# A two-layer adaLN kernel: linear features on GpSimd, projections two tiles ahead, the first norm in halves

## The chip, the cores and the metric

The kernel runs on one core of a Trainium2 chip. The metric is device time in microseconds of one execution. PE is TensorE (PEld its weight loads), DVE is VectorE, ACT is ScalarE, POOL is GpSimd, SP is SyncE, which only issues DMAs here. All data is float32.

## The reference, cut to what matters

Two batches of 1024 tokens with 128 channels pass through two layers. Each layer is attention and a feed-forward part, each behind a layer norm whose scale, shift and gate come from a small conditioning vector.

```python
mod = (silu(L0_c) @ L0_wmod)                    # sa, ca, ga, sb, cb, gb
h = layernorm(x) * (1 + ca) + sa
x = x + ga * L0_attn(h)                         # linear attention, 8 heads of 16, second-order Taylor features
h = layernorm(x) * (1 + cb) + sb
x = x + gb * L0_ffn(h)                          # 8 experts, top 2 by softmax
...
x = x + ga * L1_attn(h)                         # 16 heads of 8, only the 34 queries of largest |q| attend
x = x + gb * L1_ffn(h)                          # 8 experts, top 1
```

In L0's attention h is rms-normalised, projected to q, k and v, and each q and k is replaced by its features: one, the 16 values themselves (the linear features), and all products of two of them. The state is the sum over tokens of features of k times v.

## The kernel before, in words

Tokens are in tiles of 128 (TB = 8 tiles per batch), and blocks of 512 (NBLK = 2). The work is cut into stages A to I, each once for batch 0 and once for batch 1: A is norm, projection, features and state of layer 0's attention; B reads the state out, projects and adds the residual; C is the second norm and the router; D the eight experts (16 steps of block and expert); E norm, q, k, v of layer 1; F picks the 34 queries on DVE; G gathers, scores, softmax and output; H norm and router; I the experts.

What sets the order of instructions: each engine's stages are Python generators that yield a place between 0 and 1. The table TIMES (L65) gives for every stage the planned moments of evenly spaced places, BEHIND (L76) shifts ACT and DVE against it, and class Timetable merges the stages of one engine by these moments. PE's list (`lead`) is made first and its delays hold for the other engines; a stage waits there for the end of those in BEFORE (L87). So the numbers in TIMES have no meaning as time on the chip, only as an order. PSUM's eight banks are in rings (L165): T (two banks) for transposes, M (two banks) for projections, attention output, logits and others, U, gate, up, down with one each.

Stage A of batch 0, by engine:
- SP loads c, x of both batches, the down weights and the router's weights, then waits for all constants (L1639) and loads everything else.
- POOL makes constants (L1133 to L1165): ones, identity, iotas, and at the end four memsets, state9, wpad, dbiasg and ebg.
- DVE's norm (L1262): bn_stats and bn_aggr of eight tiles, variance, then after ACT's square root the reciprocal, the shift and four of the eight normalised tiles xn; ACT makes the other four (L855). Then DVE does columns and gate_columns of both layers, prepare (gamma into wqkv) and folds (L1246), which multiplies the output projection and the experts' down weights and biases with the gates.
- PE does the modulation matmuls (L434), turns xn (L425), the gates of layer 0 (L443), then the sums of squares of all eight tiles (L468), ACT the root (L893), DVE three steps to the reciprocal (L1294).
- Then the loop over tiles t. PE: project(t + 1) (L475), wait for the features of t, state matmuls (L492, L497), transposes of the ten feature chunks in groups of four, four and two (L503, L422). ACT: heads(t + 1) (L897), four copies out of the projection's PSUM with the rms factor: ext (L904), its continuation (L905), the linear features into `rest` (L907) and v (L908); then it copies the turned features out of PSUM (L920). DVE: three products of ext with rotated ext (L1308, L1309, L1311). Buffers of ext, feat and v have NF = 2 slots, and ACT waits for the transposes of tile t - 2 before it writes.

Stage A of batch 1 runs beside stage B and C of batch 0, and its end beside D of batch 0.

## Time and profile before

| what | us |
|---|---|
| three runs, median | 391.67 |
| lowest, highest | 390.98, 394.87 |
| the profiled execution's own time | 390.99 |
| its span, first to last instruction | 389.0 |
| PE, DVE, ACT, POOL busy in the span | 322.8, 262.6, 201.3, 22.6 |

The profile is of one execution. Its span is the time between its first and last instruction; about 2 us of the execution's time lie around it. A row of a timeline gives start, duration, engine, line, operation, output<-inputs, shape, count, and in brackets the idle time of the engine ahead of it with what ended that. PE's granted clock is given as a share of 2.4 GHz.

### The profile page before, as it was taken

The numbers are of one execution on the slowest core, as the hardware profiler recorded it, in microseconds if no ns is written. First come the engines' busy times: TensorE is split into PE (matmuls) and PEld (weight loads), VectorE is DVE, ScalarE is ACT, GpSimd is POOL, SyncE is SP. The second block draws the span as 40 slices with busy tenths as digits, with TensorE's granted clock in tenths as the row PEclk, the third lists the DMA queues.
The fourth block names the chain that finished last, engine by engine and source line by source line (L and its number), as shares of the span: only waits on it lengthen the run. The fifth ranks groups of instructions, "written<-read, shape, count | busy, mean of one in ns | idle before, by whom it ended". The sixth has DMA issues, their size and how long they took to land. (4 is left out here: it accounts for less than half of the span.)

```text
span 389.0 us, 6554 instructions
## 1 busy us (share of the span) xinstructions
PE 322.8 (83%) x2467; PEld 220.3 (57%) x2467; DVE 262.6 (68%) x731; ACT 201.3 (52%) x362; POOL 22.6 (6%) x46
## 2 busy tenths in 40 slices
PE   5768868687999999958797799886937689979996
PEld 5646534465656546746463474655524536857895
DVE  3857834675867636685799986665699777555664
ACT  2458836378585434455674458996216327326000
POOL 8000000000000000002900000002000000000000
PEclk9959999979699999985999899999976589999899
DMA  8730000000042202000311221000000000000101
GB/s 253 155 82 2 3 0 2 0 2 2 3 145 75 108 8 102 0 3 3 109 54 56 78 87 54 2 0 3 0 0 2 0 3 0 2 2 27 29 1 56
DMA packets 15735, 14.66 MB, mean 38 GB/s; under 512 B 4757, under 2 KB 13401, under 8 KB 15705
## 3 DMA queue, kind: packets, MB, share of 16 engines
q1 hardware_dynamic: 14840, 13.20, 11.0%
q10 hardware_dynamic: 864, 1.05, 0.9%
q8 instruction: 20, 0.33, 0.4%
q14 instruction: 11, 0.08, 0.1%
HBM read 13.13 MB, written 1.11 MB: 37 GB/s over the span
## 5 line engine op out<-in xcount | busy, mean ns | idle before, releaser
L604 PE MATMUL psum<-hT,gup 128*128 128x512 f32 x128 | 63.5, 620 | 0.0
L614 PEld LDWEIGHTS psum<-downg,act_sb 128*128 128x128 f32 x256 | 33.5, 194 | 21.0 <-issue 11.3
L614 PE MATMUL psum<-downg,act_sb 128*128 128x128 f32 x256 | 34.7, 280 | 5.5 <-DVE act_sb L1428 5.3
L993 ACT ACTIVATE t_sb<-psum,gub 128x512 f32<-128x512 f32 x32 | 22.0, 687 | 31.0 <-PE psum L604 20.6
L821 PE MATMUL psum<-ewg,hm 128*128 128x128 f32 x256 | 34.5, 290 | 2.3 <-DVE hm L1608 2.2
L821 PEld LDWEIGHTS psum<-ewg,hm 128*128 128x128 f32 x256 | 32.2, 200 | 7.2 <-DVE hm L1608 3.7
L604 PEld LDWEIGHTS psum<-hT,gup 128*128 128x128 f32 x128 | 23.0, 199 | 20.5 <-issue 18.6
L920 ACT ACTIVATE featT<-psum 128x512 f32<-128x512 f32 (+1 forms) x48 | 23.7, 525 | 15.8 <-PE psum L422 15.2
L1608 DVE SCALAR_TENSOR_TENSOR hm<-psum,hT 128x512 f32<-128x512 f32 x32 | 21.8, 689 | 12.7 <-PE psum L821 11.1
L422 PE MATMUL psum<-ident,feat 128*128 128x128 f32 x160 | 27.3, 310 | 1.8 <-ACT featT L920 1.8
L1410 DVE SCALAR_TENSOR_TENSOR t_sb<-t_sb,wb 128x512 f32<-128x512 f32 x32 | 21.9, 683 | 7.2 <-ACT t_sb L993 4.4
L422 PE MATMUL psum<-ident,xn 128*128 128x128 f32 x64 | 12.6, 343 | 16.1 <-issue 7.8
L422 PEld LDWEIGHTS psum<-ident,feat 128*128 128x128 f32 x160 | 19.6, 156 | 5.7 <-ACT featT L920 4.7
L492 PE MATMUL psum<-feat,v 128*32 128x128 f32 x256 | 12.6, 325 | 10.3 <-DVE feat L1311 10.2
L1330 DVE TENSOR_TENSOR x_sb<-x_sb,psum 128x512 f32<-128x512 f32 x16 | 10.8, 681 | 15.2 <-PE psum L614 6.7
L422 PEld LDWEIGHTS psum<-ident,xn 128*128 128x128 f32 x64 | 9.2, 176 | 19.1 <-issue 13.5
L1309 DVE TENSOR_TENSOR feat<-ext 128x1024 f32<-128x1024 f32 x16 | 19.5, 1218 | 0.0
L1311 DVE TENSOR_TENSOR feat<-ext 128x1024 f32<-128x1024 f32 x16 | 19.5, 1217 | 0.0
L492 PEld LDWEIGHTS psum<-feat,v 128*32 128x32 f32 x256 | 7.2, 126 | 21.1 <-DVE feat L1311 17.0
L1051 ACT ACTIVATE srow<-srow,rowst 128x1024 f32<-128x1024 f32 (+1 forms) x10 | 11.4, 1143 | 9.4 <-DVE rowst L1527 9.4
L475 PE MATMUL psum<-wqkv,hT 128*128 128x384 f32 x32 | 15.9, 590 | 0.2 <-DVE x_sb L1330 0.2
L858 ACT ACTIVATE xn<-x_sb,sd 128x128 f32<-128x128 f32 x32 | 13.2, 485 | 4.1 <-DVE sd L1278 4.1
(215 smaller groups left out, 605.4 us busy)
## 6 DMA issues: line engine op xcount, KB each, us to landing
wb<-w_rows SPq DMA_DIRECT2D x16, 512.0 KB, 3.6
x_sb<-in_L_attn_x_dram SPq DMA_DIRECT2D x4, 256.0 KB, 5.8
gup<-_L_ffn_gate_up_proj_dram SPq DMA_DIRECT2D x1, 1024.0 KB, 6.3
out_dram<-x_sb SPq DMA_DIRECT2D x4, 256.0 KB, 2.4
featT<-in_L_wmod_dram ACTq DMA_DIRECT2D x2, 384.0 KB, 3.5
downg<-in_L_ffn_down_proj_dram SPq DMA_DIRECT2D x1, 512.0 KB
ewg<-in_L_ffn_expert_W_dram SPq DMA_DIRECT2D x1, 512.0 KB
wqkv<-in_L_attn_w_kv_dram ACTq DMA_DIRECT2D x1, 128.0 KB, 4.9
```

The source lines that it names most:

```text
L422: last = nc.tensor.transpose(ps[0:rows, i * P:(i + 1) * P], src, ident[:, :])
L475: filled(mm(ps[:, 0:3 * D], hT[:, cols(b, t)], wqkv[:, :], start=True, stop=True), ("qkv", b, t))
L492: mm(sums[Q * i:Q * (i + 1), r * STW:r * STW + P], v0[:, g % NF, h, :], f[:, H0 + h], start=(t == 0 and r == 0), stop=(t == TB - 1), skip_ ...
L604: filled(mm(ps, gup[:, e, c:c + I], hT[:, bcols(b, k)], start=True, stop=True), key)
L614: last = mm(sums[k][:, t * P:(t + 1) * P], act_sb[:, i % 2, t * P:(t + 1) * P], downg[:, b, e, :], start=False, stop=(e == E - 1), skip_gr ...
L821: last = mm(sums[k][:, t * P:(t + 1) * P], hm[:, i % 2, t * P:(t + 1) * P], ewg[:, b, e, :], start=False, stop=(e == E - 1), skip_group_ch ...
L920: freed(fn(featT[:, t, c:c + w, :].rearrange("p c w -> p (c w)"), ps[:, 0:w * P], ACT.Copy), ("featT", b, t, n))
L993: freed(fn(t_sb[:, i % 2, :], ready(act, key), ACT.Gelu_apprx_sigmoid, bias=gub[:, 0, e:e + 1]), key)
L1309: v.tensor_tensor(f[:, 0:HALF // 2], own[:, 0:HALF // 2], rolled[:, 0:HALF // 2], ALU.mult)
L1311: v.tensor_tensor(f[:, HALF // 2:HALF], own[:, HALF // 2:], rolled[:, HALF // 2:], ALU.mult)\
L1410: v.scalar_tensor_tensor(out=t, in0=t, scalar=GLU_LIMIT, in1=wb[:, group % WSLOTS, e % 2, :], op0=ALU.min, op1=ALU.mult).then_inc(moe_tw, 1)
L1608: ins = v.scalar_tensor_tensor(out=hm[:, i % 2, :], in0=ps, scalar=float(e), in1=hT[:, bcols(b, k)], op0=ALU.is_equal, op1=ALU.mult)
```

## The change

- The first norm of batch 0 (SPLIT) is done in two halves of four tiles: DVE's statistics, variance, reciprocal and shift, ACT's root, and the xn tiles, two on DVE and two on ACT for each half. ACT does the second half ahead of its first modulation. The sums of squares, roots and reciprocals of batch 0 are done in two halves as well; the first four tiles' factor lets heads(0) begin, the second half follows in tile 0.
- PE projects tile t + 2, no longer t + 1, ahead of the state of tile t.
- The linear features are no longer written by ACT from PSUM (L907), but copied by POOL out of ext. PE waits for that copy (linear_ready) ahead of the state. ACT's ext waits for the products and the copy of tile t - 2; DVE and POOL wait for the transposes of tile t - 2, ACT only ahead of v.
- POOL waits for the second shift of the first norm ahead of the memsets of wpad, dbiasg and ebg; PE's wait for constants leaves out these three.
- The gates' matmuls of layer 0 move from behind the first transposes to tile 1 of the loop, those of layer 1 from tile 2 to tile 3; columns and gate columns of layer 1 move to tile 1; the fold of the output projection to tile 4; the fold of the down weights and biases to stage B of batch 0.
- TIMES and BEHIND have new numbers for all stages.

```diff
+SPLIT = {(0, 0)}
-TIMES = {("A", 0): (0.33, 19.0, 30.85, 49.8, 51.45), ("B", 0): (46.64, 53.32, 60.34),
-         ("C", 0): (72.76, 82.11, 90.64), ("D", 0): (83.43, 97.87, 112.07, 125.04, 139.47),
-         ("A", 1): (55.47, 65.4, 82.37, 96.42, 110.47), ("B", 1): (123.03, 129.8, 140.99),
-         ("C", 1): (154.02, 156.66, 161.04), ("D", 1): (152.36, 169.75, 188.08, 203.69, 221.79),
-         ("E", 0): (136.61, 145.97, 152.69), ("F", 0): (171.31, 192.65),
-         ("G", 0): (201.26, 205.9, 218.57, 230.95, 244.69), ("H", 0): (226.15, 246.97, 268.32),
-         ("I", 0): (171.26, 185.81, 209.32), ("E", 1): (147.6, 149.58, 149.8),
-         ("F", 1): (213.09, 246.35), ("G", 1): (179.04, 187.24, 196.51, 204.74, 212.46),
-         ("H", 1): (232.35, 241.24, 258.72), ("I", 1): (160.03, 171.36, 173.0)}
+TIMES = {("A", 0): (14.07, 38.87, 51.58, 69.94, 91.2), ("B", 0): (40.01, 46.35, 54.75),
+         ("C", 0): (113.62, 120.98, 128.29), ("D", 0): (25.2, 37.16, 53.44, 66.05, 79.49),
+         ("A", 1): (92.01, 115.08, 120.52, 132.7, 147.22), ("B", 1): (102.84, 118.62, 139.09),
+         ("C", 1): (191.8, 194.97, 199.98), ("D", 1): (90.14, 107.86, 125.37, 142.98, 160.55),
+         ("E", 0): (13.08, 19.93, 27.67), ("F", 0): (157.82, 184.9),
+         ("G", 0): (226.71, 237.87, 254.05, 268.04, 281.73), ("H", 0): (144.95, 169.07, 193.46),
+         ("I", 0): (236.61, 254.04, 277.4), ("E", 1): (63.14, 66.18, 67.67),
+         ("F", 1): (251.97, 285.3), ("G", 1): (33.12, 34.43, 51.62, 60.78, 71.0),
+         ("H", 1): (108.8, 117.24, 134.0), ("I", 1): (314.03, 381.49, 418.08)}
...
 PE, stage_a
-                if b == 0:
-                    yield 0.13, "gu", ()
-                    gates(0)
...
+                squares(0, "M")
+                pe.wait_ge(consts, N_CONST - N_LATE)
...
                 project(0)
+                yield 0.24, "M", ()
+                project(1)
+                if len(parts(0, b)) > 1:
+                    yield 0.242, "d", ()
+                    squares(1, "down")
...
-                    if t + 1 < TB:
-                        project(t + 1)
+                    if t + 2 < TB:
+                        project(t + 2)
...
                     pe.wait_ge(feat_ready, g + 1)
+                    pe.wait_ge(linear_ready, g + 1)
...
-                    if b == 0 and t == 2:
+                    if b == 0 and t == 1:
+                        gates(0)
+                    if b == 0 and t == 3:
                         gates(1)
...
 ACT, stage_a
                 normalise(0, b)
+                second_half(0, b)
...
                     modulate(0, b, k)
+                    if k and len(parts(0, b)) > 1:
+                        root(0)
...
-                    if g >= NF:
-                        ready(act, ("featT", *divmod(g - NF, TB), (CH - 1) // 4))
+                    if g >= NF:
+                        act.wait_ge(feat_ready, g - NF + 1)
+                        act.wait_ge(linear_ready, g - NF + 1)
...
-                    fn(rest[:, g % NF, :, 1, :], qk, ACT.Copy, scale=rms[:, b, 3, t:t + 1])
+                    if g >= NF:
+                        ready(act, ("featT", *divmod(g - NF, TB), (CH - 1) // 4))
...
 POOL
                 const(gp.memset(state9[:, :, :], 0.0))
+                pool.wait_ge(ln_shift[0], len(parts(0, 0)))
                 const(gp.memset(wpad[:, :, :, :], 0.0))
...
+            def stage_a(b):
+                for t in range(TB):
+                    yield 0.25 + 0.65 * (t - 0.5) / TB if t else 0.245
+                    g = tile_of(b, t)
+                    pool.wait_ge(ext_ready, g + 1)
+                    if g >= NF:
+                        ready(pool, ("featT", *divmod(g - NF, TB), (CH - 1) // 4))
+                    gp.tensor_copy(rest[:, g % NF, :, 1, :], ext[:, g % NF, :, 0:DH0]).then_inc(linear_ready, 1)
...
 DVE, stage_a and stage_b
                 if b == 0:
-                    columns(0)
-                    gate_columns(0)
                     prepare()
-                    columns(1)
-                    gate_columns(1)
-                    folds()
+                    gate_columns(0)
...
                     dve.wait_ge(ext_ready, g + 1)
+                    if g >= NF:
+                        ready(dve, ("featT", *divmod(g - NF, TB), (CH - 1) // 4))
...
+                    if t == 0 and len(parts(0, b)) > 1:
+                        roots(1)
+                    if b == 0 and t == 1:
+                        columns(1)
+                        gate_columns(1)
...
+                        fold_out()
...
             def stage_b(b):
+                if b == 0:
+                    yield 0.3
+                    fold_down()
```

## Rows read from the trace of the kernel before

**Rows 1.** Windows by stage: us, busy us by engine, granted clock, DMA, GB/s

```profile
74.00:108.00 34.00, 26.48 (x329) 20.05 (x330) 25.73 (x81) 23.73 (x61) 0.00 (x0) 0.80 0.01 3
108.00:165.00 57.00, 56.99 (x308) 33.56 (x307) 34.01 (x67) 29.96 (x48) 0.00 (x0) 1.00 0.22 74
182.00:265.00 83.00, 71.88 (x438) 44.18 (x438) 63.35 (x122) 58.12 (x83) 11.93 (x9) 0.96 0.15 52
265.00:306.00 41.00, 26.47 (x174) 16.84 (x174) 31.70 (x83) 14.35 (x25) 2.35 (x1) 0.78 0.00 1
```

**Rows 2.** Timeline of the start; line view of L1274 (ns min/median/max)

```profile
4.96 5.25 PE L439 MATMUL psum<-silu_c,featT 128*128 128x2 f32 x24 [0.55 <-DVE silu_c L1218]
5.92 0.87 DVE L1267 BATCH_NORM_STATS2 stats<-x_sb 128x6 f32<-128x128 f32 x4 [1.10 <-DMA x_sb<-in_L_attn_x_dram]
...
L1274 DVE TENSOR_SCALAR sd<-mv x8: 171/172/1297, 8.7 to 349.2; 128x8 f32<-128x8 f32 x8
...
9.03 0.94 POOL L1164 MEMSET ebg<- 128x1024 f32 x1
10.71 1.65 ACT L858 ACTIVATE xn<-x_sb,sd 128x128 f32<-128x128 f32 x4 [0.47 <-DVE sd L1278]
11.85 1.94 PE L422 MATMUL psum<-ident,xn 128*128 128x128 f32 x8 [1.63 <-DVE xn L1281]
13.04 0.78 ACT L865 ACTIVATE hT<-psum,modc 128x512 f32<-128x512 f32 x1 [0.68 <-PE psum L422]
15.18 0.63 ACT L890 ACTIVATE sq<-hT 128x512 f32<-128x512 f32 x1
15.64 1.22 DVE L1254 TENSOR_TENSOR downg<-downg,psum 128x1024 f32<-128x1024 f32 x1
15.86 1.95 PE L468 MATMUL psum<-ones,sq 128*128 128x1 f32 x16 [0.66 <-ACT sq L890]
18.62 0.68 DVE L1254 TENSOR_TENSOR dbiasg<-dbiasg,psum 128x512 f32<-128x512 f32 x1
19.86 0.47 ACT L904 ACTIVATE ext<-psum,rms 128x256 f32<-128x256 f32 x1 [1.84 <-DVE rms L1297]
```

**Rows 3.** Timeline of one period of the tile loop, and the gates' matmuls

```profile
33.98 1.06 PE L449 MATMUL psum<-ident,gcol 128*128 128x128 f32 x8
42.34 0.65 PE L492 MATMUL psum<-feat,v 128*32 128x128 f32 x16
43.04 0.29 DVE L1308 TENSOR_TENSOR feat<-ext 128x128 f32<-128x128 f32 x1 [0.75 <-ACT ext L905]
44.38 1.22 DVE L1311 TENSOR_TENSOR feat<-ext 128x1024 f32<-128x1024 f32 x1
44.38 0.44 PE L422 MATMUL psum<-ident,feat 128*128 128x128 f32 x2 [0.25 <-ACT featT L920]
44.66 0.81 PE L475 MATMUL psum<-wqkv,hT 128*128 128x384 f32 x2
45.65 0.64 PE L492 MATMUL psum<-feat,v 128*32 128x128 f32 x16 [0.18 <-DVE feat L1311]
```

**Rows 4.** POOL by shape, timeline of a POOL product, DVE's act product L1428

```profile
L1171 POOL TENSOR_TENSOR wo1g<-wo,gate 128x128 f32<-128x128 f32 x2 | 0.9, 461 | 0.0
L1137 POOL TENSOR_SCALAR_AFFINE_SELECT ident<-ident 128x128 f32<-128x128 f32 x1 | 0.3, 294 | 0.2 <-POOL ident L1136 0.2
...
189.66 2.75 POOL L1171 TENSOR_TENSOR ewg<-ewg,gate 128x1024 f32<-128x1024 f32 x1
...
L1428 DVE SCALAR_TENSOR_TENSOR act_sb<-u_sb,t_sb x16: 691/693/2664, 190.3 to 261.0; 128x512 f32<-128x512 f32 x16
```

**Rows 5.** Timeline of stage B of batch 0: DVE behind its two longest waits

```profile
59.48 0.20 DVE L1277 RECIPROCAL sd<-sd 128x8 f32<-128x8 f32 x1 [3.98 <-ACT sd L853]
66.97 0.17 DVE L1339 TENSOR_SCALAR dinv<-psum 128x16 f32<-128x16 f32 x1 [3.87 <-PE psum L422]
```

**Rows 6.** Timeline of DVE: the first pick of stage F of batch 0

```profile
195.96 1.22 DVE L1463 MAX8 sel<-qnT 16x8 f32<-16x1024 f32 x1 [0.48 <-ACT qnT L1027]
```

More of the change, by code:

```diff
@@ L399, in tile_of, with parts, nth, span_of @@
             return b * TB + t
+        def parts(i, b):
+            return [range(TPB), range(TPB, TB)] if (i, b) in SPLIT else [range(TB)]
+        def nth(i, b, n=0):
+            return sum(len(parts(i, c)) for c in range(b)) + n + 1
+        def span_of(tiles):
+            return slice(tiles.start, tiles.stop)
         def cols(b, t):
@@ L433, in setup, with modulation @@
                 filled(nc.tensor.transpose(ps[:, 0:2 * B], c_rows[:, :], ident[0:2 * B, 0:2 * B]), "c")
-                for l in range(2):
-                    ps = take("M", ("modc", l), 0.0)
-                    pe.wait_ge(mod_in[l], 16)
-                    moved(pe, "c")
-                    for k in range(6):
-                        last = mm(ps[:, k * B:(k + 1) * B], wmod[:, l, k * D:(k + 1) * D],
-                                  silu_c[:, l * B:(l + 1) * B], start=True, stop=True)
-                    filled(last, ("modc", l))
+                moved(pe, "c")
+                modulation(0)
+                modulation(1)
+            def modulation(l):
+                ps = take(("M", "up")[l], ("modc", l), 0.3)
+                pe.wait_ge(mod_in[l], 16)
+                for k in range(6):
+                    last = mm(ps[:, k * B:(k + 1) * B], wmod[:, l, k * D:(k + 1) * D],
+                              silu_c[:, l * B:(l + 1) * B], start=True, stop=True)
+                filled(last, ("modc", l))
             def gates(l):
@@ L881, in stage_a, with root @@
                 normalise(0, b)
+                second_half(0, b)
                 if b == 0:
                     moved(act, ("modc", 0))
+                def root(n):
+                    ts = span_of(parts(0, b)[n])
+                    ps = ready(act, ("ss", b, n))
+                    freed(fn(rms[:, b, 0, ts], ps[:, ts], ACT.Sqrt), ("ss", b, n))
                 for k in range(NBLK):
@@ L1196, in _ @@
             setup()
[L1197 removed]
+            plan.follow("POOL", dict(A=stage_a, F=stage_f))
         @block.vector
@@ L1274, in norm @@
[L1274 to L1282 removed]
+                halves = parts(i, b)
@@ new lines, in spread, with moments @@
+                def spread(tiles):
+                    for t in tiles:
+                        if i == 0 and t % TPB == 0:
+                            dve.wait_ge(x_in[b][t // TPB], 16)
+                        ins = v.bn_stats(stats[:, b, t, :], x_sb[:, tile_of(b, t), :])
+                    return mark(ins)
+                def moments(tiles, n):
+                    dve.wait_ge(dve_step, n)
+                    for t in tiles:
+                        ins = v.bn_aggr(mv[:, b, t, :], stats[:, b, t, :])
+                    settle(ins)
+                    ts = span_of(tiles)
+                    v.tensor_scalar(sd[:, b, 0, ts], mv[:, b, ts, 1], EPS, None, ALU.add).then_inc(ln_var[i], 1)
@@ new lines, in normalise @@
+                def normalise(n):
+                    tiles = halves[n]
+                    ts = span_of(tiles)
+                    dve.wait_ge(ln_sd[i], nth(i, b, n))
+                    settle(v.reciprocal(sd[:, b, 2, ts], sd[:, b, 1, ts]))
+                    v.scalar_tensor_tensor(out=sd[:, b, 3, ts], in0=mv[:, b, ts, 0], scalar=-1.0, in1=sd[:, b, 2, ts],
+                                           op0=ALU.mult, op1=ALU.mult).then_inc(ln_shift[i], 1)
+                    for t in tiles[:len(tiles) // 2]:
+                        v.tensor_scalar(xn[:, b, t, :], x_sb[:, tile_of(b, t), :], mv[:, b, t, 0:1],
+                                        sd[:, b, 2, t:t + 1], ALU.subtract, ALU.mult).then_inc(ln_xn[i][t // TPB], 1)
@@ L1284, in stage_a @@
+                last = spread(halves[0])
+                yield at
+                moments(halves[0], last)
+                if len(halves) > 1:
+                    last = spread(halves[1])
+                yield at + step
+                normalise(0)
+                if i == 0 and b == 0:
+                    columns(0)
+                if len(halves) > 1:
+                    moments(halves[1], last)
+                    normalise(1)
             def stage_a(b):
```

90 lines of the change are left out of this document (46 added, 44 removed), and 14 rows, old and new, of the table BEHIND.

## Prediction

> **What bounds the kernel now.** I read the windows by stage first, then the timeline of the first 20 us, then one period of the tile loop, and last the few places where POOL runs beside DVE. All numbers are of one execution: span 389.0 us, its own time 390.99 us. The three runs have their median at 391.67 us, 0.7 above it, so I add 0.7 at the end.
>
> The windows show what to look for [rows 1]. From 108 to 165 us PE is busy 56.99 of 57.00 us at a granted clock of 1.00: layer 0's experts for batch 0 are PE-bound. Ahead of that it is not: from 74 to 108 PE is busy 26.48 of 34.00 us at a mean granted clock of 0.80, with no engine full. From 182 to 265 PE lacks 11 us, and from 265 to 306 it lacks 14.5 us while DVE has 31.70 of 41.00. So time saved before 108 us only moves the whole rest forward: it is kept, unless the new order of the rest gives it back.
>
> **The start, batch 0.** In the timeline of the start [rows 2] the eight heads of the first tile are copied at 19.86 us, and that row says that ACT stood 1.84 us for the rms. What stands ahead on DVE are the four folding multiplications, from 15.64 us to 18.62 + 0.68 = 19.30 us; the roots come behind them. The new chain, with 0.2 us for each small DVE or ACT operation (the median of the variance's row is 0.172):
> - Statistics of four tiles end at 5.92 + 0.87 = 6.79. Four aggregates 0.4, variance 0.2 with 0.6 left for a POOL memset still running, square root 0.2: 8.1. In between DVE takes the other four statistics, 0.87: 8.8. Reciprocal and shift: 9.2. Two tiles of xn on ACT, half of 1.65: 10.0.
> - Second half: aggregates and variance 10.6, root 10.8, reciprocal and shift 11.2, two xn on ACT 12.0. ACT has this second half ahead of its first modulation in program order, so the modulation waits for it.
> - PE is held by the modulation matmuls until 4.96 + 5.25 = 10.2 in both kernels, and then turns four tiles in half of 1.94.
> - ACT: modulation 0.78, square 0.63, modulation 0.78: 14.2. PE's squares of half a batch are half of 1.95 from 13.4: 14.4. Root 0.2, ACT's second square 0.63, DVE's three steps 0.6: the heads start at 15.3 to 15.5, 4.4 us earlier.
>
> The gates' matmuls of layer 0 and the second set of columns go out of this stretch and the folds too. The new wait of POOL puts three memsets (0.94 twice, by the row at 9.03, and about half of one) behind the second shift, from about 11.3 to 13.7. Behind them on POOL stand only the copies, first needed near 16. SP's wait for all constants moves with them by 13.7 - 9.97 = 3.7 us, and so do all its loads from the down biases on (biases, the up projection, layer 1's weights). The first user of those is DVE at tile 4, more than ten microseconds later, so I cost that at nothing; without that slack it would cost up to 3.7. The memsets do meet DVE, though: the variance row's slowest took 1.297 us against 0.172, the first stands at 8.7, and POOL's memset runs from 9.03 to 9.97. If the second half's xn and the weight scaling wait for the memsets, the heads start at 16.7. Range of this term: -3.2 to -4.6; I take **-4.2**, near the end without that wait, because only one xn and the scaling come after POOL starts.
>
> **One tile of the loop.** In the period shown [rows 3], state matmuls start at 42.34 and at 45.65, 3.31 us apart. DVE's three products run from 43.04 to 44.38 + 1.22 = 45.60, 2.56 us, after 0.75 us idle for ACT's ext. PE turns the last two blocks at 44.38, projects the next tile at 44.66 (0.81), and ACT's heads wait for just that projection. So the loop is a ring: features, state, turns, projection, heads, features of two tiles on. Projecting two tiles ahead takes the projection out of it, and ACT loses the linear copy. Then the longest engine sets the period: PE 3.31 less 0.18 for features less some of the 0.25 it waits for ACT's copies, about 3.0; DVE 2.56.
>
> POOL's linear copy (128x256) is nowhere in the trace. Bounds [rows 4]: from below, AFFINE_SELECT on half as many elements with one input, 0.294; from above, twice the two-input multiplication on half as many, 0.92. I take 0.4, nearest to the one-input row. It starts with DVE's products, at the same signal, and what happens then the same rows show: DVE's act product, with two inputs in SBUF, has median 0.693 and once, beside POOL's 2.75 us multiplication at 189.66, 2.664. DVE stood until POOL had ended. So I add the copy to DVE: 2.56 + 0.4 = 2.96, a period of 3.0 instead of 3.3.
>
> The Trainium skill's page "SBUF — State Buffer", section "SBUF: two separate sides", says that DVE and GpSimd share a port pair as an exclusive lock, also for a DVE operation with two SBUF inputs against a GpSimd operation that reads SBUF. By that rule every copy is paid in full by DVE's chain or by POOL's wait; the trace agrees (2.664 against 0.693). Without the rule the period would still be PE's 3.0. What it does to the time if the copy is dear is a rival below.
>
> Seven periods save 7 x 0.3 = 2.1. Against that the gates of layer 0 (1.06 by the same kind at 33.98) now stand in the loop, where PE is nearly the bound, and so do columns, roots and the output fold on DVE: +0.9 together. Term: **-1.2**, between +0.5 (copy 0.92 and no cover) and -3.
>
> **The moved folds and batch 1's norm.** The fold of the down weights (19.30 - 15.64 = 3.7 us) goes to stage B of batch 0. DVE stands idle there twice [rows 5], 3.98 us for a root and 3.87 us for PE's turns. One gap holds it: **0**, with +3.7 if it falls beside both gaps, and less than 0 if batch 1's root, which ACT now has earlier in its order, comes sooner (-1).
>
> **Batch 1's loop**, 74 to 108 us, has the router of batch 0 between its tiles. PE stands idle 34.00 - 26.48 = 7.5 us, and for part of the time the granted clock is at its lower level (1.2 GHz), after the stretches in which PE stood. Eight periods shorter by 0.25 are **-2**; bounds 0 and -5.
>
> **The new table.** TIMES changes for every stage, so the order of everything behind is new. A stage starts no sooner than its predecessors end, so I shift it: D of batch 1 spans 161 to 230 before and 200 to 270 after; F of batch 0 (the picks) starts 10 units into it before, and at its very start after; G of batch 0 starts 40 units into it before, 27 after. E to I of batch 1 keep their places. I cost this at **0**, with -6 (less left between 265 and 306 us) and +12 as bounds; it is the widest unknown.
>
> Sum: -4.2 - 1.2 + 0 - 2 + 0 = -7.4. 390.99 - 7.4 = 383.6, and with 0.7 for the median **384.3 us**.
>
> **Rivals.**
> - *Lock.* The copy costs 0.92, POOL's memsets hold up the second half: start -3.2, loop and batch 1 nothing. 391.67 - 3.2 = 388.5, or less if one loop gains a little. For it: the 2.664 us row, and that DVE and POOL get the same signal. Against: DVE idles 0.75 in each period. This is also what the port rule of "SBUF — State Buffer" in the Trainium skill would make of a slow copy.
> - *Table forward.* Picks and gather of batch 0 go into batch 1's experts, and 265 to 306 us, where PE lacks 14.5 us, gets shorter by some 6: 378.
> - *Table back, slower.* The same picks get in the way of DVE's act products. Fourteen of them (five max, five index, four replace) are 1.22 us each [rows 6]. Each one ahead of a product that PE waits for costs PE up to 1.22: from seven on the gain of 7.4 is gone, with ten the time is 384.3 + 12.2 = 396.5. For it: F moves from the tenth unit to the first of D. Against: PE has 11 us of idle time in that stretch already, and the picks were inside it before.
> - *Nothing moves*: the loop is bound by PE's turns in any case and the folds return in stage B (+3.7). That is 391.67 - 4.2 + 3.7, about 391.
>
> **Chances.** Forecast 0.50 (its own range 379 to 388), lock 0.22, table forward 0.12, table back 0.10, nothing 0.06. Under 387.8 (faster by over 1%, about what a measurement tells from no change): 0.45 of the forecast, 0.07 of the lock, all of table forward: 0.64. Slower by over 1%: nearly all of table back, 0.10. Within 1%: 0.26. Range 376 to 392: it holds forecast, lock and table forward, and leaves out most of table back.
>
> **What would show it.** First heads near 15.5 instead of 19.86; periods near 3.0 between state matmuls of tiles 4 to 7; POOL's copy near 0.4 and DVE's products lengthened when they meet it; the down fold inside DVE's idle time of stage B; batch 0's experts PE-bound from about 101 us instead of 108. The forecast is wrong if the period stays at 3.3, if DVE's products show times of 1.6 and more, or if the stretch behind the experts of batch 0 is longer than before by more than 4 us.

## The result, and the profile after

The changed kernel takes 395.1 us (median of 15 runs, 393.48 to 397.97) against 391.67 us: a ratio of 1.0069, 95% interval 1.0041 to 1.0097. It is slower by some 0.7%, where 384.3 was forecast, and outside the range of 376 to 392. The profiled execution took 395.39 us with a span of 393.6. Here and below a median is over all runs, while a ratio is formed from the runs of a kernel that agree with one another, so the two can differ a little.

The windows of the changed kernel by stage (us, then busy us of PE, PEld, DVE, ACT and POOL, the granted clock of TensorE, DMA) answer to [rows 1]:

```profile
74.00:108.00 34.00, 28.32 (x336) 19.83 (x337) 24.94 (x67) 23.24 (x54) 3.61 (x7) 0.88 0.11 34
108.00:165.00 57.00, 56.10 (x322) 34.84 (x320) 35.65 (x70) 28.94 (x48) 0.52 (x1) 1.00 0.15 56
165.00:182.00 17.00, 10.85 (x46) 9.26 (x47) 10.31 (x54) 8.25 (x16) 7.61 (x8) 0.68 0.00 1
```

At 165 us the changed kernel is ahead: PE is busier from 74 to 108, and its last matmul ahead of the second batch's router ends at 164.10, where it ended at 167.92 before. (Before, that is the last matmul of batch 0's experts; after, these end at 163.17 and batch 1's output projection follows.) Then comes a stretch of 17 us with 7.61 us of POOL in it, and behind that the kernel is behind. These are the points of the two timelines at which the account can be read:

```
us                                          before     after
first heads of batch 0                       19.86     16.80
first state matmuls of batch 0               23.24     20.90
last state matmuls of batch 0                48.89     45.98
first heads of batch 1                       73.60     76.34
PE's last matmul ahead of the router gap    167.92    164.10
batch 1's transposed router weights         182.71    188.83
first expert matmul of batch 1              182.46    190.29
last residual of layer 0, first half        224.69    230.85
last residual of layer 0, second half       263.56    266.75
last residual                               385.59    390.15
```

**The start.** The timeline of the start, after, answers to [rows 2]:

```profile
10.96 0.81 DVE L1347 TENSOR_SCALAR xn<-x_sb,mv,sd 128x128 f32<-128x128 f32 x2
11.57 1.10 POOL L1210 MEMSET dbiasg<- 128x1024 f32 x1
11.87 0.88 DVE L1294 TENSOR_SCALAR wqkv<-wqkv,gammaq 128x128 f32<-128x128 f32 x1
12.02 1.12 PE L434 MATMUL psum<-ident,xn 128*128 128x128 f32 x4 [0.63 <-ACT xn L884]
12.66 0.63 ACT L930 ACTIVATE sq<-hT 128x512 f32<-128x512 f32 x1
13.34 1.87 PE L482 MATMUL psum<-ones,sq 128*128 128x1 f32 x8 [0.21 <-ACT sq L930]
15.07 2.91 PE L491 MATMUL psum<-wqkv,hT 128*128 128x384 f32 x4
15.87 0.17 DVE L1375 TENSOR_SCALAR rms<-rms 128x4 f32<-128x4 f32 x1
16.80 0.47 ACT L944 ACTIVATE ext<-psum,rms 128x256 f32<-128x256 f32 x1 [0.86 <-PE psum L491]
22.12 2.42 PE L434 MATMUL psum<-ident,feat 128*128 128x128 f32 x10
```

The chain in halves is there, and the heads come 3.06 us earlier. Beside POOL's memsets DVE's second pair of xn takes 0.81 us where the first pair, ahead of them, took 0.60, and the scaling of a 128x128 weight takes 0.88. But nothing waits for these: PE's turn of the second half waits for ACT's xn, and ACT's first square ends at 13.29, where the forecast had 13.4. What is late is PE. Half of the squares take 1.87 us, where all of them took 1.95 before; so the factor is ready at 16.04 and not at 15.2. The projection of the first two tiles takes 2.91 us, where that of one tile later takes 0.81, and the heads at 16.80 wait 0.86 us for it.

**The tile loop.** One tile of it, after, for [rows 3]:

```profile
41.00 1.51 ACT L961 ACTIVATE featT<-psum 128x512 f32<-128x512 f32 x3 [1.14 <-PE psum L434]
42.40 0.47 ACT L944 ACTIVATE ext<-psum,rms 128x256 f32<-128x256 f32 x1
42.45 0.64 PE L514 MATMUL psum<-feat,v 128*32 128x128 f32 x16 [0.36 <-DVE feat L1394]
43.16 0.29 DVE L1391 TENSOR_TENSOR feat<-ext 128x128 f32<-128x128 f32 x1 [0.77 <-ACT ext L945]
43.19 0.53 POOL L1227 COPY feat<-ext 128x256 f32<-128x256 f32 x1 [3.01 <-ACT ext L945]
43.37 1.42 DVE L1392 TENSOR_TENSOR feat<-ext 128x1024 f32<-128x1024 f32 x1
44.71 1.21 DVE L1394 TENSOR_TENSOR feat<-ext 128x1024 f32<-128x1024 f32 x1
45.98 0.64 PE L514 MATMUL psum<-feat,v 128*32 128x128 f32 x16 [1.05 <-DVE feat L1394]
```

Read it from the end. The state at 45.98 waits 1.05 us for DVE's products; these waited 0.77 us for ACT's ext at 42.40; and ACT had no idle time ahead of that row, since from 41.00 it made the three copies of the turned features of an earlier tile. POOL's copy takes 0.53 us, and the product beside it 1.42 us instead of 1.21. The periods alternate: the state matmuls of tiles 4 to 7 are 3.52, 2.85 and 3.53 us apart.

**Stage B of batch 0.** Here is what the forecast did not look at. First the changed kernel's PE from the state's transposes on, with the down fold on DVE:

```profile
50.13 0.63 PE L434 MATMUL psum<-ident,state 128*128 128x128 f32 x4 [1.67 <-DVE state L1413]
51.59 2.07 PE L550 MATMUL psum<-featT,smov 128*128 128x512 f32 x2 [0.84 <-ACT smov L987]
53.59 1.76 PE L553 MATMUL psum<-featT,smov 128*32 128x512 f32 x8
55.28 1.12 PE L550 MATMUL psum<-featT,smov 128*128 128x512 f32 x2
...
54.20 1.22 DVE L1313 TENSOR_TENSOR downg<-downg,psum 128x1024 f32<-128x1024 f32 x1
60.08 0.17 DVE L1431 TENSOR_SCALAR dinv<-psum 128x16 f32<-128x16 f32 x1 [2.21 <-PE psum L434]
```

and the same place in the kernel before:

```profile
53.04 0.63 PE L422 MATMUL psum<-ident,state 128*128 128x128 f32 x4 [1.67 <-DVE state L1324]
54.51 1.12 PE L526 MATMUL psum<-featT,smov 128*128 128x512 f32 x2 [0.84 <-ACT smov L944]
55.56 1.06 PE L529 MATMUL psum<-featT,smov 128*32 128x512 f32 x8
56.56 1.12 PE L526 MATMUL psum<-featT,smov 128*128 128x512 f32 x2
```

The products of the state start 2.92 us earlier, but the first two take 2.07 and 1.76 us where they took 1.12 and 1.06. The granted clock of 52 to 56 us is 0.62 after and 1.00 before. 1.65 us of the gain are gone within 4 us.

**The second batch's router.** Timeline of the changed kernel between the experts of batch 0 and those of batch 1 (DVE, PE, POOL):

```profile
165.03 1.64 DVE L1328 BATCH_NORM_STATS2 stats<-x_sb 128x6 f32<-128x128 f32 x8
169.18 1.64 DVE L1328 BATCH_NORM_STATS2 stats<-x_sb 128x6 f32<-128x128 f32 x8
172.20 2.04 PE L669 MATMUL psum<-wqv,hT 128*128 128x256 f32 x4 [0.92 <-ACT hT L896]
177.45 2.08 PE L600 MATMUL psum<-wr,hT 128*128 128x8 f32 x16
182.13 2.34 POOL L1218 TENSOR_TENSOR ewg<-ewg,gate 128x1024 f32<-128x1024 f32 x1
182.33 2.22 DVE L1465 TENSOR_TENSOR lg<-lg,lred 128x64 f32<-128x64 f32 x1
190.29 2.10 PE L628 MATMUL psum<-hT,gup 128*128 128x512 f32 x3
```

The new table puts layer 1's first norm of batch 0 (statistics at 165.03, projections at 172.20) ahead of batch 1's router (statistics at 169.18, logits at 177.45). In the kernel before the router came first, with logits at 173.44. The first projection also sets off POOL's folds of layer 1's weights; they were at 181.8 and later before, and are now in the router's chain: DVE's 128x64 product at 182.33 takes 2.22 us beside POOL's at 182.13, where that line took 0.23 before. From 167.92 and 164.10 to the next expert matmul the two kernels take 14.54 and 26.19 us. Of the 11.65 us between them 7.83 lie ahead of the logits, 2.11 between the logits and the transposed weights, and 1.71 between these and the expert matmul.

### The profile page after: what moved, and what is told of

Same layout as the page of the kernel before. It is cut to its first block and busy times, and to the rows that moved or that the text cites. A ratio compares the mean times of both kernels' runs of the same rounds, so it can differ in the third digit from the quotient of the medians.

```text
span 393.6 us, 6605 instructions
## 1 busy us (share of the span) xinstructions
PE 328.5 (83%) x2467; PEld 222.3 (56%) x2467; DVE 265.8 (68%) x737; ACT 194.7 (49%) x348; POOL 30.5 (8%) x62
## 3 DMA queue, kind: packets, MB, share of 16 engines
q10 hardware_dynamic: 864, 1.05, 0.8%
## 5 line engine op out<-in xcount | busy, mean ns | idle before, releaser
L845 PE MATMUL psum<-ewg,hm 128*128 128x128 f32 x256 | 33.6, 285 | 2.5 <-DVE hm L1700 2.5
L845 PEld LDWEIGHTS psum<-ewg,hm 128*128 128x128 f32 x256 | 31.3, 195 | 7.6 <-DVE hm L1700 4.2
L434 PE MATMUL psum<-ident,xn 128*128 128x128 f32 x64 | 14.7, 390 | 18.2 <-DVE xn L1347 8.8
L434 PE MATMUL psum<-ident,feat 128*128 128x128 f32 x160 | 26.0, 299 | 3.4 <-ACT featT L961 3.4
L434 PEld LDWEIGHTS psum<-ident,xn 128*128 128x128 f32 x64 | 11.2, 202 | 22.7 <-issue 10.8
L434 PEld LDWEIGHTS psum<-ident,feat 128*128 128x128 f32 x160 | 18.6, 150 | 7.8 <-ACT featT L961 6.8
L1392 DVE TENSOR_TENSOR feat<-ext 128x1024 f32<-128x1024 f32 x16 | 21.9, 1368 | 0.0
L1394 DVE TENSOR_TENSOR feat<-ext 128x1024 f32<-128x1024 f32 x16 | 19.6, 1226 | 0.0
L1555 DVE MAX8 sel<-qnT 16x8 f32<-16x1024 f32 x10 | 12.1, 1214 | 7.1 <-ACT qnT L1072 6.9
L896 ACT ACTIVATE hT<-psum,modc 128x512 f32<-128x512 f32 x16 | 12.3, 774 | 8.9 <-PE psum L434 8.5
L491 PE MATMUL psum<-wqkv,hT 128*128 128x384 f32 x32 | 16.7, 616 | 0.0
```

What stands on the lines that cost most here:

```text
L434: last = nc.tensor.transpose(ps[0:rows, i * P:(i + 1) * P], src, ident[:, :])
L491: filled(mm(ps[:, 0:3 * D], hT[:, cols(b, t)], wqkv[:, :], start=True, stop=True), ("qkv", b, t))
L845: last = mm(sums[k][:, t * P:(t + 1) * P], hm[:, i % 2, t * P:(t + 1) * P], ewg[:, b, e, :], start=False, stop=(e == E - 1), skip_group_ch ...
L1392: v.tensor_tensor(f[:, 0:HALF // 2], own[:, 0:HALF // 2], rolled[:, 0:HALF // 2], ALU.mult)
L1394: v.tensor_tensor(f[:, HALF // 2:HALF], own[:, HALF // 2:], rolled[:, HALF // 2:], ALU.mult)\
L1555: n = mark(v.max(sel8[:, b, c, :], vals))
```

## The experiments

Theory A: the order of the new table, with the folds that it moves, eats what the start gains. Theory B: the code's own steps give it back, whatever the order. Each run's median stands with its ratio to the kernel before, timed on the same chip.

### Table and code apart

The changed code on the old numbers, and the old code on the new ones.

```diff
-TIMES = {("A", 0): (14.07, 38.87, 51.58, 69.94, 91.2),
...
+TIMES = {("A", 0): (0.33, 19.0, 30.85, 49.8, 51.45),
...
```

These are two lines of the first; all of TIMES and BEHIND is exchanged, in the second the other way round.

> The changed kernel with the old kernel's TIMES and BEHIND. Theory A (the new order behind 108 us costs about 11 us, the rest of the change gains 5 by the start of batch 0's experts): 385 to 388 us, the first expert matmul of batch 1 near 177 to 179 us. Theory B (the copies on POOL and the new waits themselves cost the time): 394 to 396, as the changed kernel.

> The old kernel with the new TIMES and BEHIND alone. Theory A: 397 to 401 us, the first expert matmul of batch 1 7 us or more behind the old kernel's 182.46. Theory B: 390 to 393, no different from the old kernel.

The first took 398.19 us (1.0123, 1.0038 to 1.0208), the second 406.97 (1.0369, 1.0281 to 1.0457). Both theories missed the first, and the second went beyond theory A's 401. The code and its numbers belong together: by the ratios the new numbers under the old code cost some 14 us, and on the new numbers the new code is worth some 12. In the first, ScalarE's order had slipped: the exponential of the router ahead of the second deviation, a table load more (17 for 16), first pick at 204.35. So that slip was mended with one number:

```diff
-("ACT", "E", 0): 0.57
+("ACT", "E", 0): -1
```

> The changed code on the table of times of the kernel before, and with the one number for layer 1's first norm on ScalarE at -1 instead of 0.57, so that ScalarE has the order of before there: both deviations (Sqrt), then the exponentials, 16 table loads instead of 17. Theory A (the loss of e1_old_table is the order on ScalarE alone, 8 us of late picks, and the code itself is worth the 3 us that its start gains): 386 to 389. Theory B (the code's own steps give the gain back in the second batch, whatever the order at the router): 392 to 396. Neither: above 397, then what e1_old_table lost is not on ScalarE.

It took 396.81 (1.0141, 1.0077 to 1.0205). That lies between theory B's 396 and the 397 of neither, and the same slip was now on VectorE (the reciprocal of layer 1's norm behind the router's logits, at 176.22), so it decided nothing. A table fitted to the orders of all three engines came next; some of the numbers that moved, against the table of before:

```diff
-("B", 0): (46.64, 53.32, 60.34)    ("F", 0): (171.31, 192.65)   ("E", 0): (136.61, 145.97, 152.69)
+("B", 0): (44.64, 51.32, 58.34)    ("F", 0): (151.31, 173.65)   ("E", 0): (125.61, 134.97, 141.69)
-("ACT", "B", 1): 0.0
+("ACT", "B", 1): -4.0
```

> The changed code with a table of times fitted so that TensorE, VectorE and ScalarE issue the work from the second batch's first norm on in the order of the kernel before: router of the second batch ahead of layer 1's first norm, on all three engines; 16 table loads. Theory A (order alone made the loss, the code keeps what it gains at the start): 386 to 389. Theory B (the gain is given back in the second batch's tile loop and the first experts, so that little reaches the router, whatever the order): 390 to 393. Above 394 the two orders are not the cause and something of the code costs later.

It took 403.07 (1.0262, 1.0213 to 1.0310). ScalarE still had the output projection of batch 1 in another place, and batch 0's experts, which ended at 173.24 instead of 167.92, paid for that. That decided nothing either.

### The router ahead, the folds behind

In the changed kernel, layer 1's first norm was put behind the router:

```diff
-("E", 0): (13.08, 19.93, 27.67)
+("E", 0): (193.3, 198.3, 202.0)
```

> The changed kernel with only the table entry of stage E of batch 0 changed, so that the second norm and router of batch 1 come ahead of it (as in the old order). Theory A: 387 to 390 us, the router's weights turned near 180 instead of 188.8. Theory B: 394 to 396.

It took 411.81 (1.0461, 1.0347 to 1.0575): the theory fell in this form. The timeline of that run shows why (DVE and POOL):

```profile
187.64 1.99 DVE L1477 CAST topf<-topi 128x64 f32<-128x64 uint32 x1
189.66 2.29 DVE L1484 TENSOR_TENSOR lg<-iota,topf 128x64 f32<-128x64 f32 x1
...
187.22 2.35 POOL L1243 TENSOR_TENSOR x_sb<-x_sb,bo1g 128x1024 f32<-128x1024 f32 x1
189.53 2.34 POOL L1218 TENSOR_TENSOR ewg<-ewg,gate 128x1024 f32<-128x1024 f32 x1
```

The five last steps of the router on DVE took 1.99, 2.29, 1.29, 2.38 and 1.19 us; in the changed kernel they took 0.20 to 0.23 each. Each ended just behind the end of a POOL instruction. Then the folds alone were put behind the router's weights, with one wait on POOL:

```diff
+                    moved(pool, ("wT", 0, 1))
```

> The changed kernel, POOL's folds for layer 1 held back until the router weights of batch 1 are turned. If the port between DVE and POOL makes most of the loss: 389 to 391 us. If it is the order and the port only makes the 2.22 us step of the router: 392.5 to 394. If neither: 395.

It took 394.33 (1.0031, 0.9984 to 1.0077), just above the range of the smaller effect: transposed weights at 187.60 instead of 188.83. Both edits together:

> e3_router_first and e4_folds_late together: layer 1's first norm behind the second batch's router, and GpSimd's weight folds behind the router's transposed weights. Theory A (both the order and the shared port made the loss): the router's last steps on VectorE come back to about 0.2 us each, that takes 8 us from the 411.8 of the former, and the second batch's experts start at about 183 instead of 190 to 199: 398 to 404, and under 395 only if the second layer's norm isn't missed. Theory B (the port was a symptom, the late norm alone sets the end): 408 to 412.

It took 402.38 (1.0274, 1.0203 to 1.0346), inside theory A's 398 to 404: by the ratios some 7 us less than with the folds in the way. But the weights came at 186.67, 2.16 us earlier than in the changed kernel, and layer 0's second half ended later, at 273.32 for 266.75. The swap was not a clean one: the logits came on PE at 171.19, but on ScalarE, in both runs, the router's exponential stood behind layer 1's norm, and VectorE waited 3.20 us for it. So these two runs don't price the order of the changed kernel.

### The order by itself

First the swap in the old code, with stage C of batch 1 and the first moment of D moved by 12:

```diff
-("C", 1): (154.02, 156.66, 161.04), ("D", 1): (152.36, 169.75,
+("C", 1): (166.02, 168.66, 173.04), ("D", 1): (164.36, 169.75,
```

> The kernel before, old code, with one swap and nothing else: layer 1's first projections of the first batch issued ahead of the router of the second batch (two rows of the table of times moved by 12), as the changed kernel has it. If that order by itself costs the changed kernel its gain: the router's transposed weights at 186 to 189 instead of 182.71 and 394 to 397. If the order is neutral, because the earlier picks pay for the later experts: within 1.5 of the kernel before.

It took 406.4 (1.0376, 1.0269 to 1.0483; its four runs lie between 400.38 and 409.74), more than either side expected: the swap took layer 1's keys and first pick along, so that the logits came at 194.13 and the weights at 202.76. That the order can cost far more than the start gains is shown; its price in the changed kernel is not. That price needs the new code in the old order, with a table fitted until the orders of PE, DVE and ACT from the second batch's loop on were those of before. Some of its changes against the table of before (E and F of batch 1 moved by 19 and 11 as well):

```diff
-("E", 0): (136.61, 145.97, 152.69)   ("F", 0): (171.31, 192.65)   ("D", 0): (83.43,
+("E", 0): (128.61, 136.97, 140.69)   ("F", 0): (146.31, 168.65)   ("D", 0): (85.43,
-("ACT", "F", 0): -0.38    ("DVE", "B", 0): -2.4
+("ACT", "F", 0): -7.38    ("DVE", "B", 0): -0.4
```

> The changed code with a table fitted so that from the second batch's tile loop to the end TensorE, VectorE and ScalarE issue in the order of the kernel before, but for one pair of projections and one norm that change places with a neighbour (e7_order_of_before still differed in the second batch's output projection on ScalarE, and lost 7 us between 124 and 164). Theory A (the order made the loss, and the code keeps what it gains at the start): 386 to 389. Theory B (what the start gains, the second batch's loop and the first experts give back, whatever the order): 390 to 393. Above 394: something in the code costs later.

It took 393.75 (1.0015, 0.9969 to 1.0060). Theory A is out, and the median lies between theory B's 393 and the 394 above which neither holds. By the middle of the ratios the order costs the changed kernel 0.0054, some 2.1 us, but the two intervals overlap, so this price is not settled. In the order of before the code is worth nothing that can be measured. (One pair of layer 1's projections still stood ahead of batch 1's first expert matmul, at 183.03 with 1.91 us.) One window of stage B of batch 0 in this run, the granted clock third from the end:

```profile
52.00:56.00 4.00, 4.00 (x11) 0.71 (x10) 3.79 (x19) 0.56 (x1) 0.00 (x0) 0.50 0.00 0
```

and its timeline on PE:

```profile
51.43 2.08 PE L535 MATMUL psum<-featT,smov 128*128 128x512 f32 x2 [0.84 <-ACT smov L972]
53.44 1.94 PE L538 MATMUL psum<-featT,smov 128*32 128x512 f32 x8
55.30 1.96 PE L535 MATMUL psum<-featT,smov 128*128 128x512 f32 x2
70.56 1.98 PE L558 MATMUL psum<-wout0g,atT 128*128 128x128 f32 x8
```

Three products take 2.08, 1.94 and 1.96 us for 1.12, 1.06 and 1.12: 2.68 us, and the products had started 3.08 us earlier than before. The output projection at 70.56, which started at 71.00 before, pays 0.84 us more (1.98 for 1.14). The first heads of batch 1 come at 74.00, for 73.60 before, and with the same order behind them everything up to the router runs within 0.8 us of the kernel before. The gain of the start was spent before 74 us, on TensorE's clock.

### TensorE kept busy

In that kernel four matmuls were put in the gap of 1.67 us ahead of the state's transposes and two in the gap of 0.84 us behind them (each makes two records in the trace); their results are overwritten.

```diff
+            def keep_busy(n):
+                bank = RING["M"][turn["M"] % len(RING["M"])]
+                pe.wait_ge(bank_freed[bank], frees[bank])
+                for _ in range(n):
+                    mm(psum[:, bank, 0:3 * D], ident[:, :], wqkv[:, :], start=True, stop=True)
...
+                    keep_busy(4)
                 moved(pe, ("state", b))
...
+                    keep_busy(2)
                 moved(pe, ("smov", b))
```

> e14_exact_order with six matmuls more, whose results are overwritten: four (128x384) where TensorE stands for 1.67 us ahead of the state's transposes (48.2 to 49.8 there), two where it stands for 0.84 us behind them. They add at most 0.3 us of path. In e14_exact_order the granted clock fell to 0.50 right behind these two gaps, and the first three products of the state took 2.08, 1.94 and 1.96 us instead of 1.12, 1.06 and 1.12: 2.7 us, all that the start had gained. Theory A (the gaps bring the fall): the products are back at 1.06 to 1.12, the layer's output projection ends 2.5 us earlier, and 390.5 to 392 against e14_exact_order's 393.75. Theory B (the fall comes at about this time whatever TensorE does just before): products still near 2, 393.5 to 395.

It took 390.69 (0.9928, 0.9888 to 0.9968), inside theory A's range and faster than the kernel before. Its timeline on PE:

```profile
48.37 2.75 PE L430 MATMUL psum<-wqkv,ident 128*128 128x384 f32 x8
51.39 1.46 PE L430 MATMUL psum<-wqkv,ident 128*128 128x384 f32 x4
52.68 1.02 PE L545 MATMUL psum<-featT,smov 128*128 128x512 f32 x2
53.63 1.06 PE L548 MATMUL psum<-featT,smov 128*32 128x512 f32 x8
54.63 1.12 PE L545 MATMUL psum<-featT,smov 128*128 128x512 f32 x2
69.06 1.14 PE L568 MATMUL psum<-wout0g,atT 128*128 128x128 f32 x8
```

and the same window:

```profile
52.00:56.00 4.00, 4.00 (x19) 1.18 (x21) 3.96 (x18) 0.94 (x3) 0.00 (x0) 1.00 0.00 0
```

The clock stays at 1.00, the products are back at 1.02 to 1.12 us, and the output projection starts 1.50 us earlier, although the filling is too long: 2.75 us in a gap of 1.67, so that the products start 1.25 us later than without it (at most 0.3 was expected). Six matmuls that do nothing make the kernel 0.0087 faster by the ratios, 3.4 us.

### The parts of the code

All on the changed kernel's table. The first norm in one piece:

```diff
-SPLIT = {(0, 0)}
+SPLIT = set()
```

> The changed kernel with its first norm in one piece of eight tiles again (the set of split norms is empty); all else, table too, as changed. If the halves gave the 3 us by which the first heads come earlier (16.80 instead of 19.86): first heads at about 19.5 to 20 and 396 to 398.5. If the start came from the moved gate columns and folds instead: first heads under 18 and 394.5 to 396.

398.44 (1.0156, 1.0077 to 1.0234): first heads at 20.48, and by the middle of the ratios 0.0087 more than the changed kernel, 3.4 us for 3.68 at the heads. The halves make the gain of the start. That on a fixed order it reaches the end is what the medians say; the intervals overlap a little. The linear features on ScalarE again, no copy on GpSimd:

> The changed kernel with the linear features written by ScalarE again (no copy on GpSimd), one more copy of about 0.4 us per tile on ScalarE. If ScalarE's copies close the loop (the ring of e9_ring_open): period 3.4 to 3.8 us, last state of the first batch 1.5 to 3 us later than 45.98, and 396.5 to 399. If GpSimd's copy costs VectorE as much as it spares ScalarE (products at 1.42 instead of 1.22): last state within 0.5 us and 394.5 to 396.

394.88 (1.0050, 1.0009 to 1.0091), no difference that can be told from the changed kernel: the products beside no copy take 1.22 us instead of 1.42, and ScalarE has one copy of 0.47 to 0.49 us more. In the total GpSimd's copy is neutral; in the loop it gains nothing, as from tile 4 to tile 7 a period is 3.17 us without it and 3.30 with it. (In its profile the last state of batch 0 comes 2.73 us earlier than in the changed kernel, which neither side expected; 2.4 of that are there at the heads of tile 2 already, by the rate of the start, below.) Then ScalarE's order in the loop:

```diff
                     yield 0.25 + 0.65 * (t + 0.7) / TB
+                    if t + 2 < TB:
+                        heads(t + 2)
                     yield from turned(t)
+                    if t + 2 < TB:
+                        values(t + 2)
```

> The changed kernel with ScalarE's order in the tile loop changed: the q and k of tile t+2 are written as soon as the products of tile t are done, ahead of the three copies of tile t's transposed features; the v of tile t+2 stays behind them. Theory A (the loop's period of 3.1 to 3.4 us is a ring through ScalarE's copies): period 2.8 to 3.0, the last state of the first batch 1.5 to 2.5 us earlier than 45.98, and 392.5 to 394.5. Theory B (VectorE's products and the transposes bound it): last state within 0.5 us, 394.5 to 396.

390.71 (0.9966, 0.9931 to 1.0001): more than theory A expected. PE and DVE at the end of its loop:

```profile
40.98 0.65 PE L514 MATMUL psum<-feat,v 128*32 128x128 f32 x16
41.16 0.29 DVE L1401 TENSOR_TENSOR feat<-ext 128x128 f32<-128x128 f32 x1 [0.29 <-PE psum L434]
43.98 0.64 PE L514 MATMUL psum<-feat,v 128*32 128x128 f32 x16 [0.52 <-DVE feat L1404]
```

DVE's products no longer wait for ACT but for PE's transposes. From 35.52 to 43.98 three periods are 2.82 us on average, where the changed kernel has (45.98 - 36.08) / 3 = 3.30. The last state comes 2.0 us earlier, of which 0.6 are there at the first heads (16.20), ahead of what the edit changes; the first residual behind stage B comes 3.64 us earlier (63.67 for 67.31). The 1.64 us between are the clock's: it stays at 1.00 from 44 to 68 us in this run, and falls to 0.52 only from 68 to 74. With the linear features on ScalarE there too:

```diff
                 def values(t):
...
+                    fn(rest[:, g % NF, :, 1, :], ps[:, 0:2 * D].rearrange("p (h i) -> p h i", i=DH0),
+                       ACT.Copy, scale=rms[:, b, 3, t:t + 1]).then_inc(linear_ready, 1)
...
-            plan.follow("POOL", dict(A=stage_a, F=stage_f))
+            plan.follow("POOL", dict(F=stage_f))
```

The same edit, with the copy in heads, made e12_linear_on_scalar.

> e9_ring_open with the linear features written by ScalarE (no copy on GpSimd). If GpSimd's copy is neutral once the products don't wait for ScalarE: within 1 of e9_ring_open's 390.7. If its toll on VectorE's products (1.42 instead of 1.22) counts there: 388.5 to 389.7. If ScalarE's extra copy counts: above 391.7.

391.45 (0.9978, 0.9937 to 1.0019): neutral again in the total, with a period of 2.75 us.

### Toward a faster version

The open loop was joined with what the other runs had shown: with the wait of e4_folds_late, with the tables of e7_order_of_before and of e14_exact_order, and on the last with the six matmuls.

> e9_ring_open with GpSimd's weight folds behind the router's transposed weights, as in e4_folds_late, which took about 0.8 us off the changed kernel. If the port's toll sits on the router's chain there too: 389 to 390.2. If the experts of the first batch cover it: 390.4 to 391.5.

> e9_ring_open's tile loop (390.7 on the changed table, 4.4 less than the changed kernel) on the table of e7_order_of_before. If the two are independent this is 4 us under e7_order_of_before: 382 to 387. If the changed table is what the opened ring needs: 389 to 394.

> e9_ring_open's tile loop on the table of e14_exact_order. If order and loop add up: 3 to 4.5 under e14_exact_order, 382 to 386. If the first experts' stretch is bound elsewhere (DMA or weights): 387 to 391.

> e16_ring_open_exact_order (388.8) with the same six matmuls; its granted clock was at 0.50 from 48 to 55 too. Theory A: 386 to 387.5. Theory B: 388.5 to 390.

The open loop with late folds took 391.72 (0.9872, 0.9821 to 0.9923; the median is above its ranges, the ratio, some 386.7 us, below them), on the first fitted table 396.5 (1.0094, 1.0060 to 1.0129, above both its ranges), on the exact one 388.8 (0.9884, 0.9783 to 0.9985), and there with TensorE kept busy 390.13 (0.9915, 0.9877 to 0.9953). The third lies in its second range, 387 to 391: order and loop don't add up in full. That the filling gains nothing more there is against theory A for that kernel, though in its profile the clock does stay at 1.00 from 48 to 60 us, with products of 1.02 to 1.13 us; the two intervals overlap, and it isn't settled. Faster than both kernels are all of these but the one on the first fitted table, and e17_exact_order_pe_kept_busy; which of them is the best can't be told from the intervals.

## Why the prediction was wrong

- **The step that failed: "time saved before 108 us only moves the whole rest forward: it is kept, unless the new order of the rest gives it back".** Part of it was given back ahead of the second batch, in stage B, by the clock: 1.65 us in the changed kernel and 2.68 in e14_exact_order, where keeping TensorE busy gives 3.4 us back at the end. No term of the sum and no rival had this. [rows 1] showed a granted clock of 0.80 from 74 to 108, and I used it for the second batch alone, as if the clock of a stretch were a given.
- **The new table at 0, bounds -6 and +12.** In the changed kernel PE is still 3.82 us ahead at 164.10, and the 11.65 us lost up to the next expert matmul are lost in the stretch that the table reordered. The sum compared the places of D, F and G there, and not those of layer 1's norm (E) and batch 1's router (C). Over the whole kernel the price lies inside the bounds: some 2.1 us by the middle of e14_exact_order's ratio, which its interval leaves open, and some 14 in e2_new_table, under a code that it wasn't made for. The mechanism is not the rival's. From the transposed weights to the end of layer 0's first half batch 1 takes 41.98 us before and 42.02 after, so the picks were not in the way of act products; the router stood behind layer 1's norm and POOL's folds. The forecast's own sign of failure, the stretch behind batch 0's experts longer by more than 4 us, was there. The time is close to the 396.5 of "table back, slower" for another reason.
- **The start at -4.2** was mis-sized: the heads gained 3.06, just under the -3.2 end, but not for that end's reason. Its memsets slow DVE's xn and the weight scaling, and nothing waits for these. The step that failed is "PE's squares of half a batch are half of 1.95", 0.98: they took 1.87, half of TensorE's rate, and the projection behind them, no term of the sum, was the last thing that the heads waited for. This too is a matmul priced at another stretch's rate.
- **The loop at -1.2** with a period of 3.0: it is 3.30 over the last three tiles after, and (48.89 - 39.10) / 3 = 3.26 before; from the first heads to the last state it is 29.18 us after and 29.03 before, so the loop gained nothing. "Projecting two tiles ahead takes the projection out of it" is true, but the ring closes again over ACT, whose ext for tile t + 2 stands behind the copies of tile t. e9_ring_open moves just that order and has 2.82. That ACT's order could close the ring was not looked at; its 0.75 us of DVE's waiting was named for ext and then taken for cover.
- **POOL's copy at 0.4, all on DVE's chain:** it takes 0.52 and adds 0.2 to one product. The Trainium skill's page "SBUF — State Buffer", section "SBUF: two separate sides", calls the shared port pair an exclusive lock; by that rule the second to start waits for all that is left of the first. The trace agrees where POOL's instructions follow one another (2.29 us for 0.22 in e3_router_first). For one short copy it shows 0.2 only: the copy at 43.19 had 0.35 us left when the product started at 43.37, and that DVE waits for such a rest would fit, but no run here separates it. The rival *lock* at 388.5 came nearer in its terms (start -3.2, loop nothing), but not by its mechanism: without the copy the time is the same, and the memsets held up nothing.
- **The folds at 0** was right: they lie from 54.20 to 57.87 in DVE's gap, and DVE's next row waits 2.21 us for PE. **Batch 1's loop at -2** got half: first to last heads 33.02 us before, 32.03 after, and only 32.69 in e14_exact_order, in the order of before.

## What to carry to other kernels

Time gained ahead of a stretch that is bound by TensorE must be followed through that stretch's clock: the time of a matmul read in one stretch need not hold in another. Compare the duration of the same matmuls before and after, and look at what TensorE did just ahead of them. An order written as a table of times belongs to the code that it was made for; to price a change of code, keep the engines' orders as they were, and only then compare. When a wait is taken out of a loop, follow the ring once more around every engine in program order, since the next one may close it at the same length.

## What was not expected of the hardware

- Two gaps of TensorE, 1.67 and 0.84 us, stand ahead of the state's products in the kernel before as well, and its clock stayed at 1.00 there. Of the profiles of the new code with the loop as changed all ten without the filling have the clock falling between 48 and 58 us; of the three with the old code none, and these have it at 0.50 from 20 to 28 us instead. With the open loop it fell there on the fitted tables without the filling, and not on the changed kernel's own table, where it fell from 68 to 74 us. In both profiles with the gaps filled there is no fall; why the same gaps do not always bring it stays open. The Trainium skill's page "TensorE: Matmul & The Clock Gate", section "The HAM clock gate (the "warmup" mystery)", takes the lower level for the default and activity for what lifts it; by that rule the filling should hold the clock, and the trace agrees.
- Here the row of a matmul is a better witness than the granted clock. In the changed kernel the ten transposes at 22.12 take 2.42 us with a granted clock of 1.00 from 20 to 24; in e12_linear_on_scalar, whose first heads came 0.45 us earlier, eight of the ten take 1.09:

```profile
20.43 1.09 PE L434 MATMUL psum<-ident,feat 128*128 128x128 f32 x8
21.77 0.44 PE L434 MATMUL psum<-ident,feat 128*128 128x128 f32 x2 [0.25 <-ACT featT L962]
```

  So it is with the squares at 13.34 and the projection at 15.07 of the changed kernel, at a granted clock of 1.00 too; all runs of the new code have this projection at 2.91 us as long as the norm is in halves, and why TensorE is at half its rate there was not tried. With the same code up to there, but for the table, e5_old_table_act_order has eight of the transposes in 1.09 us, and from the first heads to those of tile 2 it takes 6.58 us where the changed kernel takes 8.09: this moves a run by some 1.5 us.
- A small DVE operation between long POOL instructions can take about as long as these: a cast of 64 elements a partition, with one input, took 1.99 us for 0.20 beside an addition of 2.35.
